# Graph attention on eight cores: column scores nine pairs ahead, products and splits one pair later

## The edit

Column scores of quads 8 and 9 go from pairs 8 and 9 to pairs 9 and 10, and those of tiles 40 to 63 from ten pairs ahead to nine; the x loads tied to `AHEAD` go one pair later as well. From the quad numbered 6 on, product, high copy and low subtraction go one pair later. The scales and the exponentials behind them go one pair later from range 5 on. The operations, their shapes and their number stay.

```diff
-AHEAD = 10
+AHEAD = 9
...
-        for n, at in enumerate([0, 1, 2, 3, 4, 5, 6, 8, 9]):
+        for n, at in enumerate([0, 1, 2, 3, 4, 5, 6, 9, 10]):
             SCORES_AT[at] += range(QUAD * (n + 1), QUAD * (n + 2))
         for t in range(5 * GROUP, TILES):
             SCORES_AT[t // PAIR - AHEAD].append(t)
...
         PRODUCT_AT = {1: 1, 3: 2, 4: 3, 6: 4, 7: 5}
-        PRODUCT_AT.update({2 * q - 4: q for q in range(6, QUADS)})
+        PRODUCT_AT.update({2 * q - 3: q for q in range(6, QUADS)})
 
         HIGH_AT = {2: 1, 4: 2, 5: 3, 7: 4, 8: 5}
-        HIGH_AT.update({2 * q - 2: q for q in range(6, QUADS)})
+        HIGH_AT.update({2 * q - 1: q for q in range(6, QUADS)})
 
         LOW_AT = {2: 1, 4: 2}
-        LOW_AT.update({2 * q - 1: q for q in range(3, QUADS)})
+        LOW_AT.update({2 * q - (q < 6): q for q in range(3, QUADS)})
 
         SCALES_AT = {1: 1, 3: 2, 5: 3, 7: 4}
-        SCALES_AT.update({(r - 1) * PPG - 5: r for r in range(5, GROUPS + 1)})
+        SCALES_AT.update({(r - 1) * PPG - 4: r for r in range(5, GROUPS + 1)})
```

## The program it belongs to

```python
h = x @ W.T + b_W                                   # x: 8192 x 128
e = (h @ a1)[:, None] + (h @ a2)[None, :] + b_a[0]  # 8192 x 8192
e = jnp.where(e > 0, e, 0.2 * e)
scores = jnp.where(adj > 0, e, NEG_INF)
attention = softmax(scores, axis=1)
x = layernorm(x + attention @ h)
```

## The kernel as it stood

| | before |
|---|---|
| median of 3 runs | 158.2 us |
| the profiled execution | 158.4 us |
| its span, slowest core (4) | 156.5 us |
| spans of the 8 cores | 153.5 to 156.5 us |
| VectorE busy (DVE) | 139.4 us, 89% |
| TensorE busy (PE) | 136.9 us, 87% |
| ScalarE busy (ACT) | 129.0 us, 82% |
| adjacency wait of VectorE (L714) | 2.7 us in 3 waits |
| HBM read | 39.03 MB |

### One profiled run, no edit

One profiled execution on the slowest core, in us unless ns is written; L12 is line 12 of the kernel. 1 busy time (PEld: TensorE's weight loads), 2 busy tenths in 40 slices (PEclk: granted clock), 3 DMA queues, 4 the chain that ended last, 5 costly groups with the idle time before them and its releaser, 6 DMA issues.

```text
span 156.5 us, 4198 instructions; the slowest of 8 cores (153.5 to 156.5 us)
## 1 busy us (share of the span) xinstructions
PE 136.9 (87%) x1615; PEld 122.4 (78%) x1615; DVE 139.4 (89%) x379; ACT 129.0 (82%) x176; POOL 1.1 (1%) x10
## 2 busy tenths in 40 slices
PE   6997786969897799999999997999999999799620
PEld 1685676968786699999999996998999999699520
DVE  4579999999999999999986979999999999877780
ACT  3168879799987999999996999897999999635660
POOL 2000000000000000000000000000000000000000
PEclk9999999999999689999999999999999999999985
DMA  4999999999999999999999999999999200000111
GB/s 79 190 260 378 318 325 323 330 349 318 342 336 339 350 333 338 341 355 326 301 336 335 343 324 343 335 350 347 331 341 322 86 4 0 4 2 0 50 52 48
DMA packets 7800, 39.87 MB, mean 255 GB/s; under 512 B 864, under 2 KB 2144, under 8 KB 3808
## 3 DMA queue, kind: packets, MB, share of 16 engines
q1 hardware_dynamic: 7776, 39.56, 76.5%
HBM read 39.03 MB, written 0.52 MB: 253 GB/s over the span
## 4 chain that ended last, share of the span: by engine, by line
DVE 26%; DMA 19%; ACT 10%; PE 8%; issue 6%; DVEq 0%; ACTq 0%
DMA adj_ring<-adj_t 19%; DVE edge L714 6%; ACT sign L351 6%; DVE parts L699 4%; DVE prod L665 4%; PE psum L519 3%; DVE masks L719 3%; PE psum L517 3%; DVE masks L724 3%; ACT scaled L383 2%; DVE scrap L638 2%; ACT edge L369 1%; DVE y L860 1%; ACT parts L364 1%; PE psum L556 1%
## 5 line engine op out<-in xcount | busy, mean ns | idle before, releaser
L517 PE MATMUL psum<-parts,masks 128*128 128x258 f16 x512 | 119.8, 275 | 10.0 <-DVE masks L724 6.8
L519 PE MATMUL psum<-parts,masks 128*128 128x129 f16 x1024 | 119.8, 223 | 0.0
L519 PEld LDWEIGHTS psum<-parts,masks 128*128 128x128 fp8e4 x1024 | 100.6, 98 | 7.2
L351 ACT ACTIVATE sign<-s_row,s_neg 128x1024 int8<-128x1024 f32 x63 | 68.5, 1137 | 0.0
L517 PEld LDWEIGHTS psum<-parts,masks 128*128 128x128 fp8e4 x512 | 50.7, 99 | 12.7 <-DVE masks L724 7.8
L714 DVE TENSOR_SCALAR edge<-adj_ring 128x1024 uint8<-128x1024 int32 (+1 forms) x31 | 27.8, 896 | 2.7 <-DMA adj_ring<-adj_t 2.7
L369 ACT ACTIVATE edge<-adj_ring,half 128x1024 int8<-128x1024 int32 x19 | 21.7, 1141 | 5.1 <-DMA adj_ring<-adj_t 5.1
L719 DVE SCALAR_TENSOR_TENSOR masks<-edge,sign 128x512 uint32<-128x512 uint32 (+1 forms) x33 | 22.2, 674 | 1.3 <-ACT edge L369 0.5
L724 DVE SCALAR_TENSOR_TENSOR masks<-edge,masks 128x512 uint32<-128x512 uint32 (+1 forms) x33 | 22.2, 673 | 0.3
L665 DVE TENSOR_TENSOR prod<-x_all,vk 128x1032 f32<-128x1032 f32 (+1 forms) x17 | 19.7, 1166 | 0.2
L699 DVE TENSOR_TENSOR parts<-prod,parts 128x1032 f16<-128x1032 f32 x15 | 18.4, 1228 | 0.0
(11 more groups left out here) (87 smaller groups left out, 64.8 us busy)
## 6 DMA issues: line engine op xcount, KB each, us to landing
adj_ring<-adj_t SPq DMA_DIRECT2D x31, 1024.0 KB, 26.8
x_all<-x_groups SPq DMA_DIRECT2D x7, 516.0 KB, 27.9
adj_ring<-adj_t SPq DMA_DIRECT2D x2, 512.0 KB, 9.4
x_all<-x_groups SPq DMA_DIRECT2D x2, 258.0 KB, 6.8
xt_own<-x_t SPq DMA_DIRECT2D x1, 512.0 KB, 5.7
x_rows<-x_own SPq DMA_DIRECT2D x1, 512.0 KB, 26.8
out<-o SPq DMA_DIRECT2D x8, 64.0 KB, 1.6
par<-params SPq DMA_DIRECT2D x1, 128.0 KB, 26.5
```

The source lines that it names most:

```text
L351: nc.scalar.activation(sign[:, p % SIGN_RING, k * R:(k + 1) * R], s1_row[:], ACT.Sign, bias=s2_neg[:, t:t + 1], scale=-1.0).then_inc(sign_ ...
L517: nc.tensor.matmul(acc_pos(b), mask(0), part(0, 0, PARTS), start=(t == 0), stop=(t == TILES - 1), skip_group_check=True)
L519: last = nc.tensor.matmul(acc_neg(b), mask(1), part(1, lo, lo + DA), start=False, stop=(t == TILES - 1 and lo > 0), skip_group_check=True)
```

## Measured

Run time went up by 0.99%.

The changed kernel took 159.49 us (median of 5 runs, 158.37 to 160.11), the kernel before 158.20 us (5 runs, 157.5 to 158.48). The ratio is 1.0099, with a 95% interval from 1.0062 to 1.0136: slower by 1%, or 1.3 us.

A forecast was written before the change was run, and what follows sets the result against it. From 85 us on, adjacency loads and VectorE in turn were taken to pace the slowest core. Product 11 (1.2 us) plus scores (0.4 us) behind pair 20's load add 1.6 us to 158.2: 159.8, taken as 159.7 us, range 158.4 to 160.9.

The forecast's parts named there:

- what it does before that is done inside a wait: VectorE, slowest core: work before pair 20's edge at 93.09 us fits inside a load wait; only later work sets the end.
- The wait for pair 20 grows: VectorE before pair 20's edge operation: the load wait, 1.10 us before the change, gets longer; no new size given.
- the wait two pairs earlier (at 85.15 us): VectorE's 1.20 us load wait before its edge operation at 85.15 us goes, as x loads move one pair later.
- The load cannot come earlier: Pair 20's load stood 29.41 us in full queues, with the same bytes ahead, so it cannot offset the moved work.
- the prediction's own case for the other side: Buffers come free sooner in pairs 7 to 18, loads land 1 to 1.6 us sooner; about 157.6 us, no separate chance.
- The sum behind pair 20: VectorE from 93 us to the last mask: product 11 about 1.2 us plus two tiles' scores 0.4 us, 1.6 us more.
- TensorE would idle for about 1 us at pair 20 for a low half: TensorE needs low half 10 behind mask 20, idling about 1 us, covered by its slack before the last mask.
- The end moves with the last mask: TensorE's next stretch begins when VectorE's last mask is there; the end moves by the same 1.6 us, to 159.8 us.

The follow-up runs named there:

- both traces of the changed kernel: The changed kernel as first profiled, 159.49 us (median of 5), and timed once more unaltered on another chip, 159.35 us against 157.74 us before, ratio 1.0103.

## Review

### Why the prediction was right in its number and wrong in its reason

The forecast was 159.7 us, slower, and 159.49 us came. Its reason was that work of 1.6 us moves behind VectorE's wait for the adjacency load of pair 20 (of 32 pairs of column tiles), which sets the end. That was not the main cause, and that the number was near was luck.

**The main cause is a hole in VectorE's work in pair 8.** The change took one product and four scores, 2.0 us, out of pair 8 and put nothing in their place. VectorE then stood 2.31 us for ScalarE's half of pair 9's edges, on every core of both traces of the changed kernel, and did the 2.0 us behind it, with hardly a gap up to the last mask. With the hole alone, all later work and the loads of x left as they were, the kernel took 160.28 us against 157.83 us (ratio 1.0114). With the product and the scores put back into pair 8 and the rest of the change kept, it took 158.35 us (1.0043). With only ScalarE's sum of squares moved out of the way the stand fell from 2.31 to 1.26 us and the time was 158.59 us (1.0050). So filling the hole or halving it took back about half of the loss; the other half, 0.43% (0.05 to 0.82%), goes with the rest of the change.

**The step that failed** was "what it does before that is done inside a wait", said of all VectorE work ahead of pair 20. It took the load wait at pair 20 for a fixed point to which the path ahead of it always has slack. The slack before the change was 0 to 2.7 us by core: on two cores of the kernel before VectorE waited for no load at all. What came next behind the work taken out of pair 8 was not a load but the end of another engine's chain. The row was there to be read: before the change pair 9's mask at 54.40 us on core 5 came right behind ScalarE's edge, which ended at 54.20 us, and on core 4 it was 53.77 behind 53.57 us. The Trainium skill, page "Perfetto Trace Analysis", section "Optimization Strategy", says to find the gaps on the engine in question and which instruction ends each of them; here the gap after the change is 2.32 us and ScalarE's edge operation ends it, so the trace agrees. In the kernel before there was no gap at that place to find, only an engine that was ready at the same moment.

**"The wait for pair 20 grows" did not happen.** VectorE waited for no load on any core in the first trace of the changed kernel, and on one of eight for 0.37 us in the second. The part of the step that said the wait two pairs earlier (at 85.15 us) would go came true. VectorE now came to pair 20's edges at 90.06 to 91.75 us and found them loaded. "The load cannot come earlier" fails too: on the slowest core before, that load ended a wait at 93.09 us; after, every core had it before 91.8 us. That loads would land sooner was the first half of the prediction's own case for the other side; its second half, a time of about 157.6 us, did not follow. With the hole filled, VectorE was early again, and loads held it on 5 of 8 cores for 0.7 to 1.7 us. Why that load landed sooner was not tried: no run moved the loads of x by themselves.

**The sum behind pair 20 was nearly right and is not the loss.** From pair 20's edge to the last negative mask it was forecast to grow by 1.6 us; it grew from 40.43 to 41.67 us, by 1.24. Of the 0.36 us that are missing, 0.23 us are a wait for ScalarE at pair 29 that vanished. But with the hole filled the stretch was 41.67 us as well, and the path from product 5 to the last mask was only 0.27 us longer than before on a core without load waits. Where loads do hold VectorE this shift can cost more, and the kernel with the hole filled was slower by 0.43% (0.05 to 0.82%), or 0.8 us in the mean span of its cores. How that divides between load waits, the work behind pair 20 and the rest stays open.

**That TensorE would idle for about 1 us at pair 20 for a low half** did not come: between 72 and 132 us TensorE waited for nothing on any core in the first trace of the changed kernel, and once in the second, 0.2 us for a low half at 106.23 us on core 4. The forecast gave this no part in the time.

**The end moves with the last mask.** This step held: from the last negative mask to the end it was 22.8 to 23.6 us on the cores of the kernel before and 22.8 to 23.3 us in the first trace of the changed one, 23.1 to 23.7 us in the second. With the hole alone two cores took 25.0 and 25.2 us, with output stores that were up to 4.6 and 5.0 us from issue to landing.

The number was near because two sizes happened to be near: 1.6 us of work behind the load, and 2.0 us behind the hole less what the load waits gave back. Neither number supports the other.

### What to carry to other kernels

Before work is moved one step later in an ordered queue, look at what the engine will wait for in the step that is emptied, even if it waits for nothing now: a step that ends within 0.2 us of another engine's operation is full by luck or by care, and what is taken out of it is paid in full. Here 2.0 us taken out of pair 8, with nothing else changed, made VectorE's path 2.5 us longer on a core that waited for no load. Shift such a schedule so that every step keeps its filling, or shorten the other engine's chain in the same edit. A load wait further down can forgive such a loss only up to its own length, here 0.5 to 2.7 us, and only on the cores that have it, here six of eight.

### What was not expected

- VectorE's course repeats to within 0.03 us over 78 us where no load holds it: 78.35 to 78.38 us from pair 9's positive mask to the last negative one, over two traces and 15 of 16 cores. Differences of a few tenths between versions can be read from such stretches in single traces; what they are worth in time only the timed runs show, since most cores of the kernel before had load waits as well.
- VectorE's load waits by core in one execution of the kernel before ran from 0 to 2.73 us, and the wait at pair 20 ended between 90.62 and 93.09 us on the six cores that had it.
- With the hole alone, one core had a span 1.6 us longer than another that had done the same work by the same time and had the same granted clock of 0.60 from 149 to 153 us. The longest store of the output took 4.6 us to land on the first and 3.1 us on the other. A span holds such a landing, and VectorE's rows do not show it.
- After a stand of 1.26 us or more, pair 9's mask began 0.55 us after ScalarE's edge operation ended; where VectorE had waited 0.2 to 0.4 us for such an edge from 60 us on, the step was 0.20 us.
